# A three-layer cross-interaction kernel: another order of groups, products of the first two tiles built on chip, other loads in the ramp

## The edit

The rounds run in another order (layer 1 of tile i, layer 0 of i+1, layer 2 of i-1), and the orders of DVE and ACT follow it. Tile 1's first product is also made from rows that PE picks, from a second copy of its narrow tile (XD1), so it no longer reads X. SyncE's loads come in another order, and the heads of tiles 0 and 1 are one chunk shorter. Group (2, 0, 0) becomes plain; group (0, 1, 1) has its low part made by DVE in place of POOL. The second lay of hidden rows of tiles 0 and 1, which ACT and a DMA wrote, is now copied by POOL. PE gets dummy products in two more places. Three small tensors are laid out otherwise, which is cut here.

```diff
-WARM, WARM_COLUMNS = 3, 256
+WARM, WARM_COLUMNS = (6, 2, 1), 128
 HEAD = G + 1
 HEADS = 3
-DIRECT = ((0, 0, 0),)
+PICKED = 2
+DIRECT = tuple((t, 0, 0) for t in range(PICKED))
 XSLOTS, PSLOTS, HSLOTS, LSLOTS = 4, 4, 4, 3
 BANKS = 2
...
-    groups = [(0, 0, 0), (1, 0, 0), (0, 1, 0), (0, 1, 1), (0, 1, 2), (0, 1, 3)]
-    for i in range(2, TILES + 2):
-        if i < TILES:
-            groups.append((i, 0, 0))
-        if i - 1 < TILES:
-            groups += whole(i - 1, 1)
-        groups += whole(i - 2, 2)
-    return groups
+    groups = [(0, 0, 0), (1, 0, 0)] + [(0, 1, q) for q in (0, 3, 1, 2)]
+    for i in range(1, TILES):
+        groups += whole(i, 1)
+        if i + 1 < TILES:
+            groups.append((i + 1, 0, 0))
+        groups += whole(i - 1, 2)
+    return groups + whole(TILES - 1, 2)
...
-KINDS = {(0, 0, 0): "plain", (0, 1, 0): "plain", (1, 0, 0): "plain", (0, 1, 3): "plain", (TILES - 1, 2, 3): "vector"}
+KINDS = {(0, 0, 0): "plain", (0, 1, 0): "plain", (1, 0, 0): "plain", (2, 0, 0): "plain", (0, 1, 3): "plain", (0, 1, 1): "vector", (TILES - 1, 2, 3): "vector"}
...
-          (0, 1, 0): ((True, 4), (True, 4), (False, 3), (False, 3))}
+          (1, 0, 0): ((True, 4), (True, 4), (False, 2), (False, 2)),
+          (0, 1, 0): ((True, 5), (True, 5), (False, 3), (False, 3))}
 
 
...
                     sp.wait_ge(operand_copied, COPIES[t - 1, 0, 0])
                 sp.dma_start(XD[:, :], xdup[t, :, :]).then_inc(xd_loaded, 16)
 
-            def load_weights(layer, wd):
-                n = NP[layer]
-                sp.dma_start(WS[layer], wd[:, 0:n, :]).then_inc(ws_loaded[layer], 16)
-                sp.dma_start(WF[layer][:, :, :], wd[:, n:G * Q, :]).then_inc(wf_loaded[layer], 16)
-
             def spread_hidden(t, layer):
-
-                sp.wait_ge(hidden_done[layer], t if layer == 0 else t + 1)
-                lay0, lay1 = H[layer][:, 0, :], H[layer][:, 1, :]
-                src = HID if layer == 0 else 0
-                rows = lay0[src:src + HID, :]
-                sp.dma_start(lay1[BLK:BLK + HID, :], rows).then_inc(lay1_loaded[layer], 16)
-                sp.dma_start(lay1[0:BLK, :], rows[BLK:HID, :]).then_inc(lay1_loaded[layer], 16)
-                sp.dma_start(lay1[128 - BLK:128, :], rows[0:BLK, :]).then_inc(lay1_loaded[layer], 16)
+                sp.wait_ge(hidden_done[layer], t + 1)
+                for to, rows in lay1_moves(layer):
+                    sp.dma_start(to, rows).then_inc(lay1_loaded[layer], 16)
 
 
             load_xd(0)
             sp.dma_start(CH[:, :], choice).then_inc(choice_loaded, 16)
-            sp.dma_start(W1[:, :, :], w1[:, 0:G, :]).then_inc(w1_loaded, 16)
-            sp.dma_start(W1T[:, :, :], w1t).then_inc(w1_loaded, 16)
-            sp.dma_start(W5[:, :], w1[:, G, :]).then_inc(w5_loaded, 16)
+            sp.dma_start(W1[:, :, :], w1).then_inc(w1_loaded, 16)
+            sp.dma_start(W1T[:, :, :], w1t).then_inc(w1t_loaded, 16)
+            sp.dma_start(XD1, xdup[1, :, :]).then_inc(xd1_loaded, 16)
             sp.dma_start(bias_sb[:, :], bias).then_inc(bias_loaded, 16)
-            load_x_part(1, 0, HEAD, x_head[1])
-            load_x_part(0, 0, HEAD, x_head[0])
-            load_xd(1)
-            load_weights(1, w2)
-            load_x_part(0, HEAD, XC, x_loaded[0])
-            load_weights(2, w3)
+            load_x_part(0, 0, G, x_head[0])
+            sp.dma_start(WS[1], w2[:, 0:NP[1], :]).then_inc(ws_loaded[1], 16)
+            load_x_part(0, G, XC, x_loaded[0])
+            sp.dma_start(WF[1][:, :, :], w2[:, NP[1]:G * Q, :]).then_inc(wf_loaded[1], 16)
+            load_x_part(1, 0, G, x_head[1])
+            load_x_part(1, G, XC, x_loaded[1])
             load_xd(2)
             load_x_part(2, 0, HEAD, x_head[2])
-            load_x_part(1, HEAD, XC, x_loaded[1])
+            sp.dma_start(WS[2], w3[:, 0:NP[2], :]).then_inc(ws_loaded[2], 16)
+            sp.dma_start(WF[2][:, :, :], w3[:, NP[2]:G * Q, :]).then_inc(wf_loaded[2], 16)
             load_x_part(2, HEAD, XC, x_loaded[2])
-            spread_hidden(1, 0)
-            for i in range(2, TILES + 2):
-                t = i + 1
-                if live(t) and t > HEADS:
-                    load_xd(t)
-                    if t >= XSLOTS:
-                        sp.wait_ge(product_ready, SLOT_NO[ENDS[t - XSLOTS, 2]] + 1)
-                    load_x(t)
-                spread_hidden(i - 2, 1)
-                if t == HEADS:
-                    load_xd(t)
-                    sp.wait_ge(w_low[1], 1)
-                    sp.wait_ge(w_low[2], 1)
-                    sp.wait_ge(plain_used, PLAIN_NO[0, 1, 0] + 1)
-                    load_x(t)
-                if live(i):
-                    spread_hidden(i, 0)
+            spread_hidden(0, 1)
+            for i in range(1, TILES - 1):
+                if live(i + 2):
+                    load_xd(i + 2)
+                    if i == 1:
+                        sp.wait_ge(w_low[1], 1)
+                        sp.wait_ge(w_low[2], 1)
+                        sp.wait_ge(plain_used, PLAIN_NO[0, 1, 0] + 1)
+                        load_x(i + 2)
+                spread_hidden(i, 1)
+                spread_hidden(i + 1, 0)
+                if live(i + 3):
+                    sp.wait_ge(product_ready, SLOT_NO[ENDS[i - 1, 2]] + 1)
+                    load_x(i + 3)
+            spread_hidden(TILES - 1, 1)
...
                         if c == 0:
+                            narrow(0)
                             sum_w1()
                     return
+                if g == (1, 0, 0):
+                    for c in (0, G // 2):
+                        dve.wait_ge(chosen, G + 1 + c + G // 2)
+                        one = bass.AP(XD1.tensor, XD1.offset, [list(XD1.ap[0]), [0, G // 2], list(XD1.ap[1])])
+                        last = nc.vector.tensor_tensor(ZS[:, 1, c:c + G // 2, :], one, ZP[:, c:c + G // 2, :], ALU.mult)
+                        last.then_inc(product_ready if c else part_ready, 1)
+                    return
                 dve.wait_ge(operand_copied, COPIES[t, layer, q // 2])
-                if g == (0, 1, 0):
-                    dve.wait_ge(x_head[0], 16)
+                if g == (0, 1, 1):
+                    dve.wait_ge(product_ready, SLOT_NO[1, 0, 0] + 1)
+                if layer == 1 and q % 2 == 0 and t < PICKED:
+                    dve.wait_ge(x_head[t], 16)
                 if layer == 0:
                     if t < HEADS:
                         dve.wait_ge(x_head[t], 16)
                     else:
                         dve.wait_ge(x_loaded[t % XSLOTS], 16 * (t // XSLOTS + 1))
-                if layer == 1 and q == 1 and t < HEADS:
+                if layer == 1 and q % 2 == 1 and t < HEADS:
                     dve.wait_ge(x_loaded[t], 16)
...
@@ -362,11 +373,13 @@
             def narrow(t):
 
                 u = USE_NO[t, 0, 0]
-                if t == 0:
-                    dve.wait_ge(chosen, G + 1)
-                    nc.vector.tensor_tensor(ZN[:, :], XD[:, :], HP[1][:, :], ALU.mult).then_inc(narrow_ready, 1)
+                if t:
+                    dve.wait_ge(narrow_used, t)
+                if t < PICKED:
+                    dve.wait_ge(chosen, (G + 1) * (t + 1))
+                    nc.vector.tensor_tensor(ZN[:, :], XD1 if t else XD[:, :], HP[t][:, :],
+                                            ALU.mult).then_inc(narrow_ready, 1)
                     return
-                dve.wait_ge(narrow_used, t)
                 nc.vector.tensor_tensor(ZN[:, :], HP[u % BANKS][:, :], X[:, t % XSLOTS, G, :],
                                         ALU.mult).then_inc(narrow_ready, 1)
 
@@ -396,64 +409,81 @@
                                      ACC[BANK[t, 2]][:, :].rearrange("p (b d) -> p b d", d=D), AX.X).then_inc(sum3_done, 1)
 
             product(0, 0, 0)
-            narrow(0)
             product(1, 0, 0)
+            product(0, 1, 0)
             narrow(1)
-            product(0, 1, 0)
+            sum12(0)
+            product(0, 1, 3)
             product(0, 1, 1)
-            sum12(0)
             product(0, 1, 2)
-            product(0, 1, 3)
-            for i in range(2, TILES):
-                product(i, 0, 0)
-                narrow(i)
-                product(i - 1, 1, 0)
-                product(i - 1, 1, 1)
-                product(i - 1, 1, 2)
-                sum12(i - 1)
-                low(i - 1, 1, 0)
-                product(i - 1, 1, 3)
-                product(i - 2, 2, 0)
-                product(i - 2, 2, 1)
-                product(i - 2, 2, 2)
-                low(i - 2, 2, 0)
-                product(i - 2, 2, 3)
+            low(0, 1, 1)
+            for i in range(1, TILES - 1):
+                product(i, 1, 0)
+                product(i, 1, 1)
+                product(i, 1, 2)
+                low(i, 1, 0)
+                product(i, 1, 3)
+                product(i + 1, 0, 0)
+                narrow(i + 1)
+                product(i - 1, 2, 0)
+                product(i - 1, 2, 1)
```

(188 more changed lines are left out.)

## What the kernel has to compute

```python
def _cin(x0, Ws, bs):                      # x0: (512, 32, 64), Ws: three of 128 outputs
    h = x0
    for i in range(3):
        H = h.shape[1]                     # 32, then 64, 64
        Wk = Ws[i].reshape(128, H, 32)
        xk = relu(einsum('bhd,bmd,ohm->bod', h, x0, Wk) + bs[i][None, :, None])
        if i != 2:
            outs.append(xk[:, :64])
            h = xk[:, 64:]
        else:
            outs.append(xk)
    return concatenate([o.sum(axis=-1) for o in outs], axis=1)      # (512, 256), float32
```

## The kernel as it stood

| what | before |
|---|---|
| median of 3 runs | 244.15 us (243.62 to 244.21) |
| the profiled execution | 243.66 us, span of its slowest core 241.9 us |
| PE busy | 224.0 us, 93% of the span |
| DVE busy | 207.4 us, 86% |
| ACT busy | 186.1 us, 77% |
| POOL busy | 202.7 us, 84% |

### One profiled run, no edit

The page is one execution under the profiler, slowest core; times in us unless marked ns, Lnnn a source line. Parts: engine busy times, 40 slices in busy tenths (PEclk is TensorE's granted clock), DMA queues, the critical chain, the costliest instruction groups (busy, mean ns, idle before and its releaser), DMA issues.

```text
span 241.9 us, 2517 instructions; the slowest of 8 cores (240.3 to 241.9 us)
## 1 busy us (share of the span) xinstructions
PE 224.0 (93%) x840; PEld 157.4 (65%) x840; DVE 207.4 (86%) x112; ACT 186.1 (77%) x275; POOL 202.7 (84%) x59
## 2 busy tenths in 40 slices
PE   7712999798999999999999999999999999999994
PEld 4201455566777786777678686777677777876871
DVE  0606889899999998999899998999899999976971
ACT  2107797886999979996999699996999698948631
POOL 1200599899999999999999999999999999999700
PEclk9985899999999999999999999999999999999999
DMA  6999991585650338011910355010011010001000
GB/s 119 265 320 310 326 292 37 106 232 184 199 194 3 87 117 272 1 46 43 347 45 13 76 187 206 0 43 0 20 26 43 1 32 15 1 0 45 0 5 5
DMA packets 6989, 25.79 MB, mean 107 GB/s; under 512 B 1600, under 2 KB 2112, under 8 KB 5952
## 3 DMA queue, kind: packets, MB, share of 16 engines
q1 hardware_dynamic: 6976, 25.64, 35.7%
HBM read 21.63 MB, written 0.07 MB: 90 GB/s over the span
## 4 chain that ended last, share of the span: by engine, by line
PE 74%; DMA 11%; issue 4%; ACT 3%; DVE 2%; POOL 2%; SPq 2%; ACTq 0%; DVEq 0%; POOLq 0%
PE ACC L669 20%; PE ACC L658 20%; PE ACC L662 20%; PE ACC L650 13%; DMA X<-in_xrows 5%; DMA H<-H 3%; DMA W1T<-in_w1t 3%; POOL ZL L461 2%; PE ACC L675 2%; ACT ZH L505 1%; DVE ZS L360 1%; DVE ZS L324 1%; ACT H L542 1%; ACT HP L491 0%; SPq L249 0%
## 5 line engine op out<-in xcount | busy, mean ns | idle before, releaser
L461 POOL TENSOR_TENSOR ZL<-ZS,ZH 128x2048 fp32r<-128x2048 f32 (+2 forms) x51 | 193.1, 3867 | 2.5 <-ACT ZH L505 2.5
L360 DVE TENSOR_TENSOR ZS<-HP,X 128x2048 f32<-128x2048 f32 x54 | 122.0, 2282 | 15.0 <-ACT HP L491 9.0
L505 ACT ACTIVATE ZH<-ZS 128x2048 fp32r<-128x2048 f32 (+2 forms) x52 | 81.2, 1588 | 3.8 <-DVE ZS L360 3.6
L658 PE MATMUL ACC<-ZH,WH 128*128 128x512 f32 x208 | 64.8, 425 | 0.0
L669 PE MATMUL ACC<-ZL,WH 128*128 128x512 f32 x208 | 58.4, 395 | 0.9 <-POOL ZL L461 0.8
L662 PE MATMUL ACC<-ZH,WL 128*128 128x512 f32 x208 | 57.8, 392 | 0.0
L658 PEld LDWEIGHTS ACC<-ZH,WH 128*128 128x128 f32 x208 | 39.1, 188 | 14.0 <-issue 5.7
L669 PEld LDWEIGHTS ACC<-ZL,WH 128*128 128x128 f32 x208 | 38.5, 188 | 11.2 <-POOL ZL L461 2.9
L662 PEld LDWEIGHTS ACC<-ZH,WL 128*128 128x128 f32 x208 | 39.1, 188 | 10.2 <-issue 1.9
L380 DVE TENSOR_TENSOR ZL<-ZP,ZH 128x2048 fp32r<-128x2048 f32 x16 | 36.6, 2287 | 2.4 <-ACT ZH L505 2.3
L344 DVE TENSOR_TENSOR ZP<-HP,X 128x2048 f32<-128x2048 f32 x16 | 36.7, 2291 | 1.9 <-ACT HP L532 1.8
(11 more groups left out here) (40 smaller groups left out, 115.9 us busy)
## 6 DMA issues: line engine op xcount, KB each, us to landing
X<-in_xrows SPq DMA_DIRECT2D x5, 2048.0 KB, 10.6
X<-in_xrows SPq DMA_DIRECT2D x3, 1280.0 KB, 13.4
X<-in_xrows SPq DMA_DIRECT2D x3, 768.0 KB, 16.0
XD<-in_xdup SPq DMA_DIRECT2D x8, 256.0 KB, 3.7
H<-H SPq DMA_DIRECT2D x15, 128.0 KB, 2.3
H<-H SPq DMA_DIRECT2D x30, 64.0 KB, 2.1
X<-in_w SPq DMA_DIRECT2D x1, 896.0 KB, 11.8
X<-in_w SPq DMA_DIRECT2D x1, 832.0 KB, 15.6
```

Of the source, the lines that this page charges most:

```text
L360: nc.vector.tensor_tensor(ZS[:, m % PSLOTS, :, :], h, x, ALU.mult).then_inc(product_ready, 1)
L461: nc.gpsimd.tensor_tensor(ZL[:, n % LSLOTS, c, :], ZS[:, m % PSLOTS, c, :], ZH[:, n % HSLOTS, c, :], ALU.subtract).then_inc(low_by_pool, 1)
L505: nc.scalar.activation(ZH[:, n % HSLOTS, c, :], src, ACT.Copy).then_inc(high_ready, 1)
L658: nc.tensor.matmul(acc, wh[:, k, :], ZH[:, n % HSLOTS, c, :], start=(first and k == 0), stop=False)
```

## Timing with the edit

The edit cost 2.6% of the run time.

The changed kernel takes 251.23 us (median of 4 runs, 248.86 to 261.16) beside 244.18 us for the kernel before. In some executions one or two dies (halves of the chip, four cores each) had cores at a clock near 0.88; from here on only the others are compared, and by them the changed kernel takes 250.46 us (median of 3): ratio 1.026, interval 1.018 to 1.034. It is slower, where 236.6 us was forecast.

What follows compares the result with a forecast made beforehand. PE, POOL and DVE were taken as balanced and nearly full from about 60 us, leaving time only in the ramp: PE's 9.5 us less 2 gives 7.5, and 244.15 - 7.5 = 236.65, say 236.6 us; range 233.2 to 240.6 us.

Steps and rivals of the forecast that it cites:

- 7.5 us were to be gained in the ramp: Start of the kernel, before about 60 us: about 9.5 us gained by PE, less 2 held back by DVE and POOL.
- all three engines would run at their old rates: From about 60 us on, PE, DVE and POOL keep their earlier pace, so the early gain of 7.5 us reaches the end.
- Hidden rows that come late: Slower case: PE waits about 1.5 us in each of six rounds, 9 us against 7.5 gained, 245.6 us; slower: chance 0.05.
- PE's long wait from 10 to 22 us: Early in the kernel, PE waits 9.42 us for tile 1's first product, which needs X; the change removes that wait.
- layer 1 of tile 0 would start at 18 to 20 us: On PE, instead of at 28.67 us, estimated by the queues' 310 GB/s: 9 to 10 us earlier.
- VectorE would be 5 to 6 us ahead: DVE still makes every product at 2.28 us, waits for tile 0's second X part and takes one more low part.
- PE's 9.5 us less 2 us: Gain reaching the kernel's end: PE's earlier start of about 9.5 us, less 2 that DVE and POOL hold back, 7.5 us.
- The smallest lead counts: After the start of the kernel, the engine least far ahead of its old times sets the gain, put at 7.5 us.
- GpSimd would lose 7.7 us of subtraction: POOL loses two full groups, at least 7.7 us, but gets eight small hidden-row copies, estimated at half to all of that.
- a new order of rounds could gain nothing: From about 60 us on engines are balanced: reordering gains almost nothing and costs only if a hidden layer comes too late.

Runs made afterwards that it cites:

- the late load: The changed kernel with tile 3's 2 MB X load issued after the six hidden-row copies: 244.59 to 246.19 us on one chip, 247.21 and 248.32 us on another.

## Afterwards

### Why the prediction was wrong

**The main cause.** The change moved GpSimd's subtraction of layer 2's weights behind tile 1's layer 1, where it ends at 56 us instead of near 41 us. Those weights are staged in the slot that tile 3's X needs, so its 2 MB load was issued at 56.15 us instead of 45.28 us, straight ahead of the hidden rows that tile 2's layer 1 needs. On the slowest core the last of those small copies took 9.23 us, ScalarE waited 5.9 us for it, PE 4.7 us, and PE's clock was 0.83 from 70 to 80 us. PE's step from layer 2 of tile 0 to layer 2 of tile 1 took 33.1 us instead of 26.6 us: +6.5 us. With the load issued behind the copies the wait vanished on every core, and the kernel took 244.6 to 246.2 us on one chip, and 247.2 and 248.3 us beside 252.15 us for the unaltered one on another. With the subtraction early and the old rounds it took 243.1 to 244.9 us.

**How the miss adds up.** On the slowest core 7.5 us were to be gained in the ramp and 1.8 us were there at layer 2 of tile 0: 5.7 us missing. The one step cost 6.5 us, and the later rounds and the end, at about 0.35 us a round, 1.8 us more. That is 14.0 us, beside the 13.9 us between 236.6 us and the 250.46 us measured.

**That after the ramp all three engines would run at their old rates: the step that failed.** Hidden rows that come late were named as the only risk behind the ramp, as PE waiting 1.5 us in every round, and a slower kernel got 5 chances in 100. The damage came once, 6.5 us in one step, through the DMA queue; beside it each round took 26.9 us instead of 26.6. No step of the forecast followed the moved subtraction to what it releases: it was seen as GpSimd's work, not as the gate of a 2 MB load.

**That PE's long wait from 10 to 22 us would go: right.** PE did 9.80 us of work from 12 to 24 us instead of 2.58.

**That layer 1 of tile 0 would start at 18 to 20 us, 9 to 10 us earlier: wrong size.** It started at 25.05 us instead of 28.67 on the slowest core, and 4.4 us earlier on the mean of the eight (23.5 against 27.9). The sum counted the bytes in the queue and not the chain: tile 1's picks stand ahead of the last chunk of tile 0's sum, which PE starts only at 17.24 us, ScalarE's table load of 1.28 us now comes behind that sum at 18.44 us, and the second lay of hidden rows waits for four copies by GpSimd (2.61 us) and a rounding of weights. The slowest core lost 3.5 us more than the quickest (21.50 us): its small weight tensor W1T was used at 9.43 us instead of 7.57, and its clock was 0.75 from 12 to 18 us instead of 1.00. With the load issued behind the copies and the table load put back at the start as well, the kernel took 243.1 and 243.7 us, against 244.6 to 246.2 us with that load alone put behind the copies. The Trainium skill, "ScalarE: Activation LUTs", section "What ACT_TABLE_LOAD costs", gives about 1283 ns for the load; the trace agrees.

**That VectorE would be 5 to 6 us ahead, and that PE's 9.5 us less 2 us would reach the end: wrong, the term of the sum that failed in the ramp.** From its third large product on, VectorE stops only briefly until the hole near 65 us. It starts that product at 23.4 us on the mean of the eight cores (21.55 to 26.03), and at 24.5 us before (23.46 to 26.14): 1.2 us ahead. PE's lead at layer 2 of tile 0 was then 1.6 us on the mean, 1.8 us on the slowest core. "The smallest lead counts" fits that, but was not applied: the sum took PE's lead as its base, and no row stood behind the 2 us taken off. With the new ramp, the old rounds and the subtraction early, the kernel took 0.9975 (0.994 to 1.0009) of the time before: no gain clear of the noise, and 1.0 us of the mean core's span.

**That GpSimd would lose 7.7 us of subtraction and get back half to all of it as small copies: right.** It had 8.7 us less of its main work and 4.9 us of copies.

**That a new order of rounds could gain nothing, and might cost: right in kind.** Each round takes 26.9 us instead of 26.6, and with the old rounds and the new ramp it is 26.57 us again. GpSimd, which worked from 47 to 219 us without a gap before, now stops 0.2 us a round for ScalarE; that the relu of tile i+1's layer 0, its copy to PSUM and the next product leave no slack there is argued, not shown.

**Open.** Why the same collision costs ScalarE 5.9 us on one core and none on another in one execution: the load was issued at 56.15 us on the first and 53.49 us on the second, but a core that issued it at 57.06 us waited 2.4 us, and no run varied that alone. How much of the 0.9 us given back after the new ramp is due to which of its parts was not tried either. Nor was the changed kernel run with the subtraction alone put back early and the new rounds kept, so that the subtraction is the origin rests on the traces, and on the runs with the old rounds: there VectorE waited 7.4 to 12.8 us for tile 3's X with the late subtraction, and not at all with the early one.

### What to carry to other kernels

When a change moves an operation later, follow what its end releases: a buffer that is lent out (weights staged in a data slot) makes a small subtraction the gate of a large load. Order a shared DMA queue by need, and keep large loads from standing right ahead of small copies on the critical path. Where three engines are all near full, an earlier start of one is worth only the lead of the last, here 1.2 us on VectorE and not the 9 us forecast for PE; and on eight cores a wait of varying length costs its worst case.

### What the runs showed of the hardware

- Six small copies right behind a 2 MB load in one queue landed in 6.0 to 10.1 us (the medians of each core), and in 2.0 to 2.3 us with the load issued behind them.
- One collision, the same program on eight cores: the wait for the hidden copies was none to 5.93 us in one execution, and the spans spread over 8.3 us instead of 1.6.
- SyncE can be held while it issues: one of six small copies behind the 2 MB load took 2.54 us to issue, where the others took 0.51 to 0.59; in the kernel before one took 2.16 us, 8 us behind the load.
- The granted clock differed from one set of runs to another by more than the change did: the kernel before took 244 us first, then 263, 253.5 and 245 us in the three later sets. In the first of these its clock was 0.86 to 0.88 on at least six of its eight cores each time, while most cores of the kernels with the new ramp had 0.96 to 1.00 beside it; in the second all kernels lay at 0.92 to 0.98, and the late load, worth 4 to 5 us elsewhere, made no difference. Why is open.
